# Last iteration of a low-rank attention woven with the first block of the feed-forward stage

### What does this kernel compute?

```python
# stage A: linear attention, 16 heads of 32, chunks of tokens, running state kv
q, k, v = x @ wq.T, x @ wk.T, x @ wv.T
q = (q @ fq1_w.T + fq1_b) * (q @ fq2_w.T + fq2_b)     # k likewise
s = where(tril, q @ k.T, 0)                           # in a chunk, per head
o = q @ kv + s @ v                                    # kv: sum of k.T @ v of the chunks before
o = o * rsqrt(mean(o * o, -1) + EPS) * norm_w         # per head
x = layernorm(x + o @ wo.T)
# stage B: feed-forward in fp8, 512 -> 2 x 2048 -> 512
g, u = x8 @ w_gating[0], x8 @ w_gating[1]             # fp8 in, bf16 out
x = layernorm(x + fp8(gelu(g) * u) @ w_linear)
# stage C: causal attention, one head of 128 (stage B makes its K, Q and V too)
# stage D: feed-forward with a router and low-rank experts
```

### What does the change do?

The last iteration of stage A gets an order of its own. `kt` and `st` of the last chunk are gone from it, since no later chunk reads that state. For block 7, even chunks keep `on`, `ms` and `rms` in the tile `xt` (free by then) and odd chunks in the old buffers. The jobs of stage B `x`, `g` 0 to 4 and `u` 0 to 3 of its first block now stand between the jobs of the last three chunks of stage A, and with them their elementwise steps. The first eleven two-bank jobs of stage B take turns in banks 0 to 3 alone, where before from the third on it was banks 0 to 5. On-chip memory: `qf`, `kf` and `vv` become separate tiles for even and odd blocks, and the even ones are allocated last, so that stage B's tiles come to lie where block 7 doesn't reach. The load of Wk, Wq and Wv for the end of stage B is issued before stage A's last stores instead of behind them, and their split into two parts comes at pair 6 instead of pair 4.

```diff
@@ -174,9 +174,7 @@
         xt = s.sb("xt", [P, DC, BT], F32)
         qk, tt = early32[:, 0, :, :], early32[:, 1, :, :]
         xh, xl = early[:, 2, :, :], early[:, 3, :, :]
-        qf = s.sb("qf", [P, 2, DC, BT], F32)
-        kf = s.sb("kf", [P, 2, DC, BT], F32)
-        vv = s.sb("vv", [P, 2, CH, D], F32)
+        odd = [s.sb(n, [P, DC, BT], F32) for n in ("qf1", "kf1", "vv1")]
         kt = s.sb("kt", [P, D], F32)
         sm = s.sb("sm", [P, 2, G, DC, P], F32)
         kv = s.sb("kv", [P, 2, G, P], F32)
@@ -192,8 +190,10 @@
         rstd = s.sb("rstd", [P, CH], F32)
         wst = s.sb("wst", [P, HALF], F32)
         wr8 = s.sb("wr8", [P, HALF], FP8)
-
-        nat = [qf[:, 1, :, :], kf[:, 1, :, :], vv[:, 1, :, :], sm[:, 1, :, :, :].rearrange("p g k t -> p g (k t)")]
+        even = [s.sb(n, [P, DC, BT], F32) for n in ("qf0", "kf0", "vv0")]
+        qf, kf, vv = ([e, o] for e, o in zip(even, odd))
+
+        nat = [w[:, :, :] for w in odd] + [sm[:, 1, :, :, :].rearrange("p g k t -> p g (k t)")]
         fqw = small[:, 0:4 * DK].rearrange("p (n d) -> p n d", n=4)
         fqb, nw = small[:, 4 * DK:4 * DK + 4], small[:, 4 * DK + 4:4 * DK + 5]
         fqs = small[:, 4 * DK + 5:4 * DK + 6]
@@ -213,6 +213,18 @@
         last = NB - 1
 
 
+
+        def on_of(b, c):
+
+            return xt[:, 0, :] if b == last and c % 2 == 0 else on[:, :]
+
+        def ms_of(b, c):
+
+            return xt[:, 1, 0:H] if b == last and c % 2 == 0 else ms[:, :]
+
+        def rms_of(b, c):
+
+            return xt[:, 1, H:2 * H] if b == last and c % 2 == 0 else rms[:, :]
 
         def front():
             w = [[("w", n, k) for k in range(DC)] for n in range(4)]
@@ -241,9 +253,12 @@
             return jobs
 
         order = front()
-        for i in range(1, NB + 1):
+        for i in range(1, NB):
             order += iteration(i)
-        order += [("r", last, 3), ("y", last, 2), ("oT", last, 3), ("y", last, 3)]
+        b, p = last, last - 1
+        order += [("s", b, 0), ("kt", b, 0), ("y", p, 2), ("r", p, 3), ("st", b, 0), ("kt", b, 1), ("s", b, 1), ("o", b, 0), ("st", b, 1), ("r", b, 0),
+                  ("kt", b, 2), ("s", b, 2), ("oT", p, 3), ("o", b, 1), ("st", b, 2), ("r", b, 1), ("s", b, 3), ("y", p, 3), ("oT", b, 0), ("o", b, 2),
+                  ("y", b, 0), ("r", b, 2), ("o", b, 3), ("oT", b, 1), ("y", b, 1), ("r", b, 3), ("oT", b, 2), ("y", b, 2), ("oT", b, 3), ("y", b, 3)]
 
 
         act_order, dve_order, pool_order, pe_order, counts = [], [], [], [], []
@@ -290,7 +305,9 @@
                 dve_order += [("norm", b, c - 1)] * (c > 0) + [(w, b, c) for w in ("y", "bs", "ba", "var")] + [("norm", b, c)] * (c == CH - 1)
                 pool_order.append(("rstd", b, c))
 
-            ahead = next(((x[1], x[2]) for x in order[n + 2:n + 3] if x[0] == "oT"), None)
+            ahead = next(((x[1], x[2]) for x in order[n + 2:n + 3] if x[0] == "oT" and x[1:] != (last, 3)), None)
+            if name == ("y", last, 2):
+                ahead = (last, 3)
             if ahead:
                 dve_order.append(("on", *ahead))
             counts.append((name, (len(pe_order), len(act_order), len(dve_order), len(pool_order))))
@@ -390,7 +407,7 @@
                 done = L.done(*name)
                 if kind == "rms":
                     wait_for(pool, 0, (V, ("eps", b, c)))
-                    nc.gpsimd.tensor_tensor(rms[:, :], ms[:, :], const["mhalf"][:, 0:H], ALU.pow).then_inc(*done)
+                    nc.gpsimd.tensor_tensor(rms_of(b, c), ms_of(b, c), const["mhalf"][:, 0:H], ALU.pow).then_inc(*done)
                 else:
                     wait_for(pool, 0, (V, ("var", b, c)))
                     nc.gpsimd.tensor_tensor(rstd[:, c:c + 1], var[:, c:c + 1], const["mhalf"][:, 0:1], ALU.pow).then_inc(*done)
@@ -434,7 +451,7 @@
                         needs.append((V, ("wl", 0 if kind == "qf" else 1, DC - 1)))
                     wait_for(dve, 0, *needs)
                     two = slice(2 * c, 2 * c + 2)
-                    v.scalar_tensor_tensor(out[:, b % 2, two, :], psum[:, two, :], fqb[:, col:col + 1], tt[:, two, :], ALU.add, ALU.mult).then_inc(*done)
+                    v.scalar_tensor_tensor(out[b % 2][:, two, :], psum[:, two, :], fqb[:, col:col + 1], tt[:, two, :], ALU.add, ALU.mult).then_inc(*done)
                 elif kind == "sm":
                     h = name[3]
                     two = slice(2 * h, 2 * h + 2)
@@ -450,14 +467,14 @@
                     v.tensor_tensor(kv[:, (c + 1) % 2, :, :], bank[7][:, :].rearrange("p (g q) -> p g q", g=G), bdm, ALU.mult).then_inc(*done)
                 elif kind == "sum":
                     wait_for(dve, 0, (A, ("sq", b, c)))
-                    v.tensor_reduce(ms[:, :], ot[:, :, :].rearrange("p g (j d) -> p (g j) d", d=DK), AX_X, ALU.add).then_inc(*done)
+                    v.tensor_reduce(ms_of(b, c), ot[:, :, :].rearrange("p g (j d) -> p (g j) d", d=DK), AX_X, ALU.add).then_inc(*done)
                 elif kind == "eps":
                     wait_for(dve, 0, (V, ("sum", b, c)))
-                    v.tensor_scalar(ms[:, :], ms[:, :], 1.0 / DK, EPS, ALU.mult, ALU.add).then_inc(*done)
+                    v.tensor_scalar(ms_of(b, c), ms_of(b, c), 1.0 / DK, EPS, ALU.mult, ALU.add).then_inc(*done)
                 elif kind == "on":
                     wait_for(dve, 0, (L, ("rms", b, c)))
-                    heads = on[:, :].rearrange("p (h d) -> p h d", h=H)
-                    v.tensor_tensor(heads, heads, rms[:, :, None].broadcast_to([P, H, DK]), ALU.mult).then_inc(*done)
+                    heads = on_of(b, c).rearrange("p (h d) -> p h d", h=H)
+                    v.tensor_tensor(heads, heads, rms_of(b, c)[:, :, None].broadcast_to([P, H, DK]), ALU.mult).then_inc(*done)
                 elif kind == "ol":
                     wait_for(dve, 0, (A, ("oh", b, c)))
                     v.tensor_tensor(ol[:, :, :].rearrange("p m t -> p (m t)"), bank_of("oT", b, c)[:, :], as_f32(oh[:, :, :]).rearrange("p m t -> p (m t)"), ALU.subtract).then_inc(*done)
@@ -523,7 +540,7 @@
                 if kind == "sq":
 
                     wait_for(act, 0, (A, ("rr", b, c)))
-                    nc.scalar.activation(ot[:, :, :].rearrange("p g t -> p (g t)"), on[:, :], ACT.Square).then_inc(*done)
+                    nc.scalar.activation(ot[:, :, :].rearrange("p g t -> p (g t)"), on_of(b, c), ACT.Square).then_inc(*done)
                     continue
                 src = bank_of(job, b, c)[:, :]
                 needs = [(M, (job, b, c))]
@@ -534,7 +551,7 @@
                     elif b:
                         needs.append((M, ("k2", b - 1)))
                 elif kind == "v":
-                    out = vv[:, b % 2, c, :]
+                    out = vv[b % 2][:, c, :]
                     if b >= 2:
                         needs.append((M, ("o", b - 2, CH - 1)))
                     if b == 1:
@@ -548,8 +565,13 @@
                     needs += [(V, ("sum", b, c - 1))] if c else [(V, ("sum", b - 1, CH - 1))] if b else []
                 elif kind == "rr":
 
-                    out = on[:, :]
-                    needs += [(M, ("oT", b, c - 1))] if c else [(M, ("oT", b - 1, CH - 1))] if b else []
+                    out = on_of(b, c)
+                    if (b, c) == (last, 0):
+                        needs.append((V, ("xl", last, DC - 1)))
+                    elif b == last:
+                        needs.append((M, ("oT", b, c - 2) if c > 1 else ("oT", b - 1, CH - 1)))
+                    else:
+                        needs += [(M, ("oT", b, c - 1))] if c else [(M, ("oT", b - 1, CH - 1))] if b else []
                 else:
                     out = oh[:, :, :].rearrange("p m t -> p (m t)")
                     needs += [(M, ("y", b, c - 1))] if c else [(M, ("y", b - 1, CH - 1))] if b else []
@@ -599,25 +621,25 @@
                 elif kind == "kt":
                     wait_for(pe, 0, *needs, (V, ("kf", b, 1)))
                     for k in range(DC):
-                        done = t.transpose(out[:, k * P:(k + 1) * P], kf[:, u, k, tokens], ident[:, :])
+                        done = t.transpose(out[:, k * P:(k + 1) * P], kf[u][:, k, tokens], ident[:, :])
                 elif kind == "s":
 
                     wait_for(pe, 0, *needs, (V, ("kf", b, 1)))
                     for g in range(DC):
                         for j in range(G):
                             heads = slice(DK * j, DK * (j + 1))
-                            done = t.matmul(bank[j][:, g * P:(g + 1) * P], kf[heads, u, g, tokens], qf[heads, u, g, tokens], start=True, stop=True, skip_group_check=True)
+                            done = t.matmul(bank[j][:, g * P:(g + 1) * P], kf[u][heads, g, tokens], qf[u][heads, g, tokens], start=True, stop=True, skip_group_check=True)
                 elif kind == "o":
 
                     state_of = [(V, ("kv", b, m - 1))] if m else [(V, ("kv", b - 1, CH - 1))] if b else []
```

(32 more changed lines are left out.)

### What does the profiler show before the change?

The page is one execution under the profiler, slowest core; times in us unless marked ns, Lnnn a source line. Parts: engine busy times, 40 slices in busy tenths (PEclk is TensorE's granted clock), DMA queues, the critical chain, the costliest instruction groups (busy, mean ns, idle before and its releaser), DMA issues.

```text
span 1540.5 us, 23863 instructions
## 1 busy us (share of the span) xinstructions
PE 1470.2 (95%) x9484; PEld 1008.8 (65%) x9484; DVE 1007.8 (65%) x1967; ACT 734.6 (48%) x1040; POOL 342.3 (22%) x259
## 2 busy tenths in 40 slices
PE   8999999999999978899999999999999999999998
PEld 6677777777777766444555554546666665667886
DVE  3355646464645354897787778774888888666665
ACT  4333333332333323688768867863433444432333
POOL 0021212121111122000000000000666776760001
PEclk9999999999999999999999999999999999999999
DMA  7203031213030250101001101002300000000112
GB/s 266 80 27 108 27 108 55 83 52 107 29 107 13 75 191 13 37 0 56 28 29 55 55 1 55 1 26 74 91 1 1 1 1 1 0 1 28 55 55 82
DMA packets 43904, 79.93 MB, mean 52 GB/s; under 512 B 7073, under 2 KB 14881, under 8 KB 42386
## 3 DMA queue, kind: packets, MB, share of 16 engines
q1 hardware_dynamic: 43794, 78.41, 14.9%
HBM read 53.24 MB, written 25.17 MB: 51 GB/s over the span
## 4 chain that ended last, share of the span: by engine, by line
PE 61%; issue 19%; DVE 14%; ACT 3%; POOL 2%; DMA 0%; SPq 0%; DVEq 0%; POOLq 0%; ACTq 0%
PE psum L125 12%; PE psum L127 12%; PE psum L126 12%; PE psum L1335 6%; PE psum L978 3%; PE psum L985 3%; DVE sm L447 3%; PE psum L594 2%; PE psum L1313 2%; PE psum L620 2%; PE psum L615 2%; PE psum L609 2%; DVE c_mx L1256 1%; PE psum L624 1%; PE psum L629 1%
## 5 line engine op out<-in xcount | busy, mean ns | idle before, releaser
L978 PE MATMUL psum<-early,high 128*128 128x512 fp8e4 x1024 | 234.9, 382 | 10.2 <-DVE low_r L950 4.1
L978 PEld LDWEIGHTS psum<-early,high 128*128 128x128 fp8e4 x1024 | 98.2, 98 | 132.4 <-ACT early L857 6.6
L1184 POOL TENSOR_TENSOR c_ls<-c_ls,c_pr 128x512 f32<-128x512 f32 (+2 forms) x136 | 161.8, 1190 | 63.9 <-ACT c_pr L1229 54.5
L393 POOL TENSOR_TENSOR rms<-ms,mhalf 128x16 f32<-128x16 f32 x32 | 93.1, 2910 | 365.6 <-DVE ms L456 365.6
L1229 ACT ACTIVATE c_pr<-c_sc 128x512 f32<-128x512 f32 (+2 forms) x144 | 85.1, 594 | 151.5 <-DVE c_sc L1271 136.5
L1335 PE MATMUL psum<-c_pr,V 128*128 128x512 f32 (+2 forms) x288 | 138.3, 566 | 3.7 <-ACT c_pr L1229 2.5
L125 PE MATMUL psum<-Qh_r,Kh 128*128 128x512 f32 (+1 forms) x272 | 140.0, 515 | 0.0
L1271 DVE TENSOR_TENSOR c_sc<-psum,c_mb 128x512 f32<-128x512 f32 (+2 forms) x144 | 91.8, 640 | 42.8 <-PE psum L127 32.8
L985 PE MATMUL psum<-high,b_act 128*128 128x512 fp8e4 x512 | 117.3, 383 | 2.4 <-DVE Ql_r L955 2.2
L125 PE MATMUL psum<-early_r,high_r 128*128 128x512 f32 x256 | 107.1, 418 | 5.5 <-DVE early_r L419 5.5
L126 PE MATMUL psum<-Ql_r,Kh 128*128 128x512 f32 (+1 forms) x272 | 104.9, 386 | 0.0
(11 more groups left out here) (230 smaller groups left out, 3250.7 us busy)
## 6 DMA issues: line engine op xcount, KB each, us to landing
low<-x_dram SPq DMA_DIRECT2D x9, 1024.0 KB, 5.6
wst<-in_L_ffn_w_gating SPq DMA_DIRECT2D x16, 512.0 KB, 4.6
xs<-in_L_attn_x SPq DMA_DIRECT2D x8, 1024.0 KB, 7.9
xt<-in_x_turned SPq DMA_DIRECT2D x7, 1024.0 KB, 4.8
x_dram<-xs SPq DMA_DIRECT2D x7, 1024.0 KB, 4.8
x_dram<-low SPq DMA_DIRECT2D x5, 1024.0 KB, 4.3
wst<-in_L_ffn_w_linear SPq DMA_DIRECT2D x16, 256.0 KB, 4.6
high<-x_dram SPq DMA_DIRECT2D x4, 1024.0 KB, 6.4
```

The costliest lines, as they stand in the source:

```text
L393: nc.gpsimd.tensor_tensor(rms[:, :], ms[:, :], const["mhalf"][:, 0:H], ALU.pow).then_inc(*done)
L978: last = t.matmul(out[:, h, :], w8g[:, tile + k, (2 * m + h) * P:(2 * m + h + 1) * P], x8[:, u, k, :], start=k == 0, stop=k == DC - 1)
L1184: nc.gpsimd.tensor_tensor(ls[:, i % 2, q0:], ls[:, i % 2, q0:], pr[:, g % SLOTS, q0:], ALU.add).then_inc(*L.done(*name))
```

### How long did it take before?

| | before |
|---|---|
| median of 3 runs | 1538.15 us |
| the profiled execution | 1542.17 us |
| its span | 1540.5 us |
| granted TensorE clock, mean | 0.984 |
| TensorE busy | 1470.2 us (95%) |
| VectorE busy | 1007.8 us (65%) |
| ScalarE busy | 734.6 us (48%) |
| GpSimd busy | 342.3 us (22%) |

### What was predicted before the run?

The prediction took stage A's last iteration as bound by the norm's chain and the feed-forward's first block by VectorE and ScalarE; of at most 34 us in their 108 us it took 20 us, giving 1518 us, range 1508 to 1530 us.

### Faster or slower?

Faster: a run takes 1.2% less time than it did.

The kernel with the change takes 1519.93 us, the median of 4 runs (1518.52 to 1522.29), against 1538.00 us on the same chip: 18.1 us less, a ratio of 0.9878 with a 95% interval of 0.9862 to 0.9894. The profiled execution took 1522.29 us, the longest of its four, with a span of 1520.5 us; that of before, 1542.17 us, was also longer than its timed ones (1537.54 to 1539.66 us).

What follows compares the result with a forecast made beforehand.

Steps and rivals of the forecast that it cites:

- the two stretches: 550 to 625 us, stage A's last iteration, bound by waits; 625 to 658 us, feed-forward's first block, bound by VectorE and ScalarE.
- the waits of 4.4 us: In stage A's last iteration, TensorE stands still 4.4 us before single jobs, waiting for the norm's chain with GpSimd's 2.9 us.
- TensorE's need: From 550 to 658 us, 83.6 us of TensorE work less 8 us for the low clock: about 74 us needed.
- the most to be won: From 550 to 658 us, 108 us long with TensorE needing about 74 us, at most some 34 us can be won.
- the allowance: The feed-forward's first block was laid out to end 20 to 26 us earlier; allowing for slips, 20 us was taken.
- The way to a longer time: VectorE batches ahead of norm steps and two remaining buffer pairs make TensorE wait per eviction: near 1543 us; chance of slower 0.04.
- work in the holes: Work of the feed-forward's first block (625 to 658 us) fills the waits of stage A's last iteration; no separate size given.
- buffers for alternate chunks: In stage A's last iteration, alternate chunks get their own buffers so that their chains overlap; no separate size given.
- a dropped state update: In stage A's last iteration, a needless turn and state update are dropped, about 1.5 us of TensorE, an estimate.
- Elementwise batches in front of the chain: VectorE works in order, so in the woven stretch an elementwise batch of some 4 us can hold up a chain step.
- The low clock: Over 550 to 658 us, its price is estimated at 8 us of TensorE, from 0.13 of the first 75 us.
- The shift reaches the end: Behind the first block TensorE is busy 58.21 of 62 us, so the 20 us should reach the kernel's end whole.

### Why was the prediction right, and what in it was not?

**The main cause.** The change takes 18.1 us off because TensorE waits far less in the last iteration of stage A, and two parts share that about evenly. The new order of stage A's own jobs (with it the second buffer and the dropped state update), with the feed-forward left at its old place, took 1528.59 against 1539.22 us, 10.6 us less; the weave adds the rest. In the joint (from just ahead of the last iteration to the turn of the feed-forward's second block, 104.88 us before) the new layout of memory alone gave 105.03 us, layout and order 93.02 us, and the whole change 83.36 us: 12.0 us for the order and 9.7 us for the weave on top of it. Each figure is from one execution, and the same work ahead of any woven job took 1.8 us more or less in two of them, at a clock of 0.87 and 0.90, so which part is the larger isn't shown. TensorE's idle time in the joint went from 23.4 to 16.3 to 9.4 us, and its busy time from 81.5 to 76.7 to 74.0 us as the granted clock rose from 0.90 to 0.93 to 0.96.

**What bounds the two stretches: right, with one wait put down to the wrong cause.** The prediction read the last iteration as bound by waits and the feed-forward's first block as bound by VectorE and ScalarE, and took their sum. After the change VectorE is busy 54.71 of the 75 us from 550 us on, where it was 36.31, and the work is the same; in what is left of the first block, 625 to 640 us, ScalarE is busy 14.77 and VectorE 13.88 of 15 us. The prediction put the waits of 4.4 us on the norm's chain and GpSimd. That holds for the first, 4.45 us. The other, 4.41 us before the last output projection, ends with the low part of the turn back (`ol`), and VectorE's timeline of the kernel before shows what stands ahead of that:

```profile
613.74 0.69 DVE L460 TENSOR_TENSOR on<-on,rms 128x512 f32<-128x512 f32 x1 [3.02 <-POOL rms L393]
...
618.44 0.43 DVE L907 TENSOR_SCALAR early<-early 128x1024 bf16<-128x1024 bf16 x1
618.78 0.68 DVE L463 TENSOR_TENSOR ol<-psum,oh 128x512 fp32r<-128x512 f32 x1
```

The norm was done at 614.43 us, and ScalarE's half of the turn back (`oh`) at 616.06 us. The layer-norm steps of the output projection before and four elementwise steps of the feed-forward's first pair, which already stood here, came before `ol` in VectorE's list. The Trainium skill, Perfetto Trace Analysis, section Optimization Strategy, says that where the most contended engine changes over time, interleaving those regimes may pay, in addition to optimizing within each. The trace agrees with both: 9.7 us of the joint came from the weave and 12.0 us from the order within stage A.

**The size: right, by a sum that left the two parts together.** It set TensorE's need at 74 us of a stretch of 108, the most to be won at 34 us, the first block's end 20 to 26 us earlier, and took 20 us. This counts busy times and doesn't depend on which of its reasons is true; that the allowance fitted, 20 against 18.1 us, is in part luck. The turn of the second block starts 22.7 us earlier (630.16 instead of 652.88), of which 1.2 us was already there ahead of the last iteration. The need was about right: the joint has 2.1 us less of TensorE's work than that stretch of 108 us, and TensorE is busy 73.96 us in it after the change, at a clock of 0.96, and 72.5 us at 0.98 in the run with one buffer for the norm. The way to a longer time that the prediction named, TensorE waiting for each eviction from the four banks, didn't come: the waits in the joint that end with ScalarE in the first block are 0.38 and 1.86 us, where before they were 0.38, 1.04, 0.85 and 1.25 us.

**What it put the gain down to: half right.** It gave three reasons in one sentence: work in the holes, buffers for alternate chunks, a dropped state update. The new order of stage A's own jobs, which brings about half, is not among them.
- Work in the holes is true, but in the old order little came of it. There, with one buffer, feed-forward jobs (fewer than in the change) woven in where the banks were free took 1536.65 against 1539.22 us, within the noise. The joint was 5.5 us shorter, 1.8 us of it ahead of the first woven job. One of the two largest holes, 4.45 us before the first turn back, wasn't reached this way, since the scores still come behind it and use the four banks. In the new order other jobs of stage A itself stand there, the wait is 1.43 us, and the last scores are through 30 us earlier (they start at 567.26 instead of 596.94 us), so that the banks are free.
- The second buffer, so that the chains of two chunks overlap, is the step that failed. With one buffer, each `r` (the turn of a chunk's output) put behind the turn back of the chunk before, and the weave kept, the kernel took 1516.70 against 1539.32 us, a ratio of 0.9851 (0.9827 to 0.9874) against 0.9878 (0.9862 to 0.9894) for the change. With the weave in place, what hides a chunk's chain is other work between its `r` and its turn back, whether that is the next chunk or not; without the weave one buffer was not tried. The same section of the Trainium skill says that the same gap coming again and again can mean too few buffers. Here TensorE's waits before the turns back were 8.8 us together; they fell to 3.0 us with as few buffers as before and to 1.4 us with two, and the kernel with two was not faster.
- The dropped turn and state update were estimated at 1.5 us of TensorE. Put back, they cost 1.3 us of TensorE's busy time and 0.9 us of the joint.

**Elementwise batches in front of the chain: right as a mechanism, no lever.** The prediction feared that a batch of some 4 us in VectorE's list could hold up a step of the chain. The last two output projections do wait, 1.90 and 3.40 us, with such a batch in front of their low part. With the turns back put ahead of them those two waits went and 2.08 and 3.29 us stood before the turns back; the kernel took 1519.48 us (ratio 0.9875). The work of the norm and of the batches is in one list of VectorE, and the Trainium skill, Trainium Architecture — The Big Picture, section Inside one NeuronCore, says that each engine has its own instruction stream and meets the others through semaphores alone; the trace agrees. VectorE's timeline of the kernel with the change shows the low part of the turn back (`ol`) going straight behind the batch:

```profile
610.11 0.42 DVE L932 TENSOR_SCALAR early<-early 128x1024 bf16<-128x1024 bf16 x1
610.45 0.69 DVE L950 TENSOR_SCALAR b_act<-early 128x1024 fp8e4<-128x1024 bf16 x1
611.05 0.69 DVE L480 TENSOR_TENSOR ol<-psum,oh 128x512 fp32r<-128x512 f32 x1
```

The step on ScalarE that it needs besides (`oh`) had been done at 608.99 us, 2.1 us earlier. That step had itself begun 1.7 us behind the end of the turn back (606.66 us), since two steps of the feed-forward came before it in ScalarE's list, so both lists held the low part up:

```profile
608.40 0.59 ACT L579 ACTIVATE oh<-psum 128x512 fp32r<-128x512 f32 x1
```

The low part begins without a wait of its own, and the last output projection starts at 611.79 us, 0.05 us after its end (611.74).

**The low clock.** Its price was estimated at 8 us. TensorE's busy time in the joint fell by 7.5 us, 1.3 us of that by the dropped jobs, which leaves 6.2 us that went with the clock, uncertain by the 2 us or so by which single executions differ. Some is still paid: behind the waits of 1.90 and 3.40 us the projections still run in part at the low clock (matmuls of 0.63 us instead of 0.40).

**The shift reaches the end: right in essence.** At the turn of block 1 it is 22.7 us, at the end of the profiled executions 20.0 us, in the medians 18.1 us. Part of the difference is the clock in the last block of the feed-forward (last section), which the change doesn't touch. From the turn to the end the eight profiled kernels took 885.7 to 890.3 us, and the profiled execution of after has the longest of these.

**Left open.** Which jobs of the new order give its 12.0 us was not taken apart, nor what the second buffer does in it without the weave. The joint was 3.3 us shorter with one buffer than with two, of which 1.4 us is TensorE's busy time, at a clock of 0.98 instead of 0.96; whether the places of the jobs made the rest was not tried.

### What carries over to other kernels?

Where one stage ends in a chain that waits and the next begins bound by another engine, add up each engine's busy time over both and compare it with their length: here that bound was 34 us, and 21.5 us of it came. Before a second stage is woven in, put the stage's own independent jobs into its waits; that gave about half here, and opened the banks that the weave needed. Try one buffer before giving a second its memory: with other work between the steps of the chain, the second brought nothing here.

### What did the runs show of the hardware?

The clock costs differently after the same wait. TensorE's timelines of the kernel before and of the kernel after, in the last block of the feed-forward, where both do the same work:

```profile
1046.71 0.44 PE L1313 MATMUL psum<-Kh,Qh_r 128*128 128x384 f32 x1 [2.44 <-DVE c_mx L1256]
...
1047.64 7.08 PE L985 MATMUL psum<-high,b_act 128*128 128x512 fp8e4 x32
```

```profile
1024.08 0.44 PE L1338 MATMUL psum<-Kh,Qh_r 128*128 128x384 f32 x1 [2.44 <-DVE c_mx L1281]
...
1025.00 8.77 PE L1010 MATMUL psum<-high,b_act 128*128 128x512 fp8e4 x32
```

Behind an idle time of 2.44 us in both, the same 32 matmuls took 7.08 us in one and 8.77 us in the other, at a granted clock of 1.00 (1040 to 1060 us) and 0.91 (1017.34 to 1037.34 us). So 1.7 us of the saving were lost in this execution to something that the change doesn't touch, and differences of this size between single profiles say little. The kernel before shows the same without any change: its 19 executions on one chip fall into three groups, 1536.9 to 1537.8 us at a mean granted clock of 0.99, 1538.8 to 1539.8 us at 0.987 and 1542.2 to 1543.0 us at 0.984. The profiled executions of before and of the layout alone had 0.984, the others 0.989 to 0.993, so the 21.5 us of the joint may flatter the change by a few us; the medians are 18.1 us apart. Of the two levels, 1.2 and 2.4 GHz, the low one showed as matmuls of 0.63 us instead of 0.40 us; the Trainium skill, TensorE: Matmul & The Clock Gate, section What's actually happening, says that the low one is the default and that activity lifts it. The low matmuls behind the waits of 1.90 and 3.40 us agree; what decides it after equal waits no run here shows.
